# Graph attention and a mixture of experts on one core: rows of mean one, one relu and one mask matmul a turn, the ELU summed on VectorE, and loops written out

## The chip, the core and the metric

The kernel runs on one core of one Trainium2 chip. The metric is the device time of one execution in microseconds; the median of the runs of the kernel before is 719.65 us. TensorE is called PE here (its weight loads PEld), VectorE DVE, ScalarE ACT, GpSimd POOL, SyncE SP.

## The reference

128 graphs of 128 nodes with 128 features each go through a graph attention layer and then a mixture of eight experts, each behind a layer norm and with a residual.

```python
def gnn(feat, adj):
    h = feat @ W
    logits = swap(h @ a_1) + h @ a_2 + (h @ a_12) @ swap(h)
    e = where(adj > 0, leaky_relu(logits, 0.2), -9e15)
    h_prime = softmax(e) @ feat
    return elu(feat @ W_1 + h_prime @ W_2)

def ffn(x):
    H = gelu(x @ W1 + b1)
    probs = softmax(H @ Wg + bg)
    e = argmax(probs)
    return probs[e] * (H @ Wd[e] + bd[e])

x = x + gnn(layernorm(x), adj)
x = x + ffn(layernorm(x))
```

## The kernel before

The program has two parts. **The first part** takes the graphs in 32 groups of four (`NG`, `TPG`). It is a software pipeline of 39 slots: in slot t each engine works for group t (statistics of x), t-1 (normalised rows `fn`, their transpose, the product with `pair`), t-2 (`f2` = fn W_2, logits, leaky relu), t-3 (softmax, attention, the output `hout`), t-4 (ELU and the residual), t-5 (second norm and the hidden layer), t-6 (gate) and t-7 (the row's place in the experts' lists, and its sending to HBM). **The second part** takes the rows back, sorted by expert, in 34 groups: hidden layer, the expert's product (L693), output.

Each engine has its own instruction queue, executed in order; the functions `slot` of each engine write the order down by hand, and semaphores join the engines. `slots` emits the first 12 slots of the first part with constant waits, then a hardware loop (`Fori`) over 20 slots, four a turn, and the last seven again with constants; the second part has 8 slots, a loop of 24 and the rest. In a loop the wait values are computed in registers, and `hold` puts a one-element instruction (`spare`) behind such waits on POOL and DVE.

What the prediction's steps touch, by line:

- POOL, slot: `add` (L402: rowb = ex + rr, the residual sum of group t-4), `send` (L425: four indirect DMAs of group t-7), `power` twice (L390, L392: variance + eps to the power -1/2; first `rowb` for the second norm, then `rstd` for the first), `number` (L411, L413).
- DVE, slot: xn (L1008, waits for the first power), route steps, fn (L906, waits for `rstd`), rr (L979: max(hout, 0) + x), ex (L981: min(exp, 1) - 1), desti (L1090: the rows' addresses, which `send` waits for), vcol (L916, L917: a per-row term of the logits), pr (L968: the softmax's division), xT_lo, f2 (L926, L927), statistics, gate steps.
- PE, slot: f2 with 129 columns (L507), four pairs of a mask product and a logit product (L522, L523), the transposes of pr (L534) and the rest.
- ACT: relu in four instructions with `vcol` as bias (L752), and gT with a bias (L726).
- SP: loads of x and adj, the load of x waiting for rr (`elu_pos`) four groups before.

Of the kernel before, what the change touches and what calls it, by code (L numbers as in the profile page):

```python
# [42 lines left out]


def back(t, by, n_groups):

# [4 lines left out]


def after(eng, sem, g, ago=0, per=1, last=None):


    n = (g.n - ago + 1) * per
    if isinstance(n, int):
        if n <= 0:
            return
        if last is not None:  # L60
            n = min(n, last * per)
    eng.wait_ge(sem, n)


def build(nc, x, adj, g_w, g_a1, g_a2, g_a12, g_w1, g_w2, f_w1, f_b1, f_wg, f_bg, f_wd, f_bd, rows, out):
# [11 lines left out]
    DEPTH1, PEEL1 = 7, 12  # L77
    DEPTH2, PEEL2 = 4, 8

    ctx = ExitStack()  # L80
    with ctx:
# [51 lines left out]
        mv = sb("mv", [P, 2, TPG, 2])  # L133
        ve = sb("ve", [P, 2, TPG])
# [5 lines left out]
        vcol = sb("vcol", [P, 2, TPG])  # L140
# [67 lines left out]
        def bank(b):  # L208
# [26 lines left out]
        def hold(eng, *waits):  # L235


            waits = [w for w in waits if w]
            for s, n in waits:
                eng.wait_ge(s, n)  # L240
            if any(not isinstance(n, int) for _, n in waits):
                one = spare[:, used_spare[0]:used_spare[0] + 1]
                used_spare[0] += 1
                if eng.engine == mybir.EngineType.Pool:
                    nc.gpsimd.tensor_tensor(one, half[0:1, 0:1], half[0:1, 0:1], ALU.add)  # L245
                else:
                    nc.vector.memset(one, 0.0)
# [5 lines left out]
        def of(sem_, g, ago=0, per=1):  # L253

            n = (g.n - ago + 1) * per
            return None if isinstance(n, int) and n <= 0 else (sem_, n)

        def landed(sem_, g, per, ago=0):


            if isinstance(g.n, int):
                n = ((g.n - g.two) // 2 + 1 - ago // 2) * 16 * per
                return (sem_, n) if n > 0 else None
            return (sem_, (g.n + (2 - g.two - ago)) * (8 * per))
# [985 lines left out]
```

## Time and profile before

| | |
|---|---|
| median of three runs | 719.65 us (718.92 to 723.29) |
| the profiled execution | 722.0 us, its span 720.2 us |
| PE busy | 620.5 us, 86% of the span |
| DVE busy | 516.1 us, 72% |
| ACT busy | 462.9 us, 64% |
| POOL busy | 451.1 us, 63% |

Busy time counts instructions on the engine; register work, branches and semaphore waits are not in it. The span falls into the first part (to about 459 us) and the second (from 466 us). A wait is shown in brackets behind the instruction that ended it, with the instruction of another engine that released it.

### The profile page before, as it was taken

What the parts mean: (1) busy time and instruction counts of PE and PEld (TensorE: products, weight loads), DVE (VectorE), ACT (ScalarE), POOL (GpSimd) and SP (SyncE); (2) the same over time, 40 slices, a digit from 0 to 9 for tenths busy, and PEclk for the clock granted to TensorE, in tenths of its full rate; (3) what the DMA queues carried; (4) which work ended last, traced back from release to release, by engine and by line L of the source; (5) the groups of instructions that cost most, each with busy time, mean ns of one, the idle gap of its engine ahead of it and who ended that gap; (6) DMA issues with size and microseconds to landing.
All of it is one profiled execution on the core that took longest, in us unless ns stands there. A gap on an engine that the chain in (4) does not pass through costs nothing.

```text
span 720.2 us, 18264 instructions
## 1 busy us (share of the span) xinstructions
PE 620.5 (86%) x4458; PEld 510.0 (71%) x4459; DVE 516.1 (72%) x2173; ACT 462.9 (64%) x972; POOL 451.1 (63%) x692
## 2 busy tenths in 40 slices
PE   3789989898898898898898885089999999999994
PEld 2667777676676677676676653079889898998993
DVE  4689999888889889889789853445656555565651
ACT  1569989898897888888788974054444444444540
POOL 5134777777777777777777664406555565655566
PEclk9999999999999999999999997589999999999998
DMA  5522121211211212112111000313232222323220
GB/s 136 159 62 67 54 78 57 75 57 49 77 55 53 72 52 69 59 48 77 55 44 52 25 27 24 91 28 84 72 82 69 79 78 68 81 70 80 71 64 29
DMA packets 66302, 47.33 MB, mean 66 GB/s; under 512 B 9143, under 2 KB 60855, under 8 KB 66258
## 3 DMA queue, kind: packets, MB, share of 16 engines
q1 hardware_dynamic: 56626, 29.15, 15.1%
q0 software_dynamic: 8480, 17.13, 7.4%
q10 hardware_dynamic: 1152, 0.54, 0.3%
q8 instruction: 19, 0.31, 0.2%
q14 instruction: 25, 0.20, 0.1%
HBM read 29.13 MB, written 18.17 MB: 66 GB/s over the span
## 4 chain that ended last, share of the span: by engine, by line
PE 35%; POOL 23%; issue 22%; DVE 9%; ACT 1%; POOLq 1%; DMA 1%; SPq 0%; DVEq 0%; ACTq 0%
PE ps L693 15%; POOL rows L425 12%; PE ps L570 6%; PE ps L572 5%; PE ps L571 5%; POOL rowb L392 3%; DVE fn L906 2%; PE ps L662 2%; POOL rstd L392 2%; DVE xn L1008 2%; POOL ve L390 2%; POOL spare L245 2%; POOL out L452 1%; DVE pr L968 1%; DVE ex L981 1%
## 5 line engine op out<-in xcount | busy, mean ns | idle before, releaser
L452 POOL DMA_INDIRECT out<-xb,desti x136 | 133.4, 981 | 50.0 <-issue 49.7
L425 POOL DMA_INDIRECT rows<-rowb,desti x128 | 132.1, 1032 | 43.8 <-issue 35.9
L841 ACT ACTIVATE hT<-ps,b1f 128x512 f32<-128x512 f32 x136 | 89.9, 691 | 88.6 <-PE ps L572 88.2
L693 PE MATMUL ps<-wd,hT 128*128 x1088 | 126.9, 275 | 0.0
L693 PEld LDWEIGHTS ps<-wd,hT 128*128 128x128 f32 x1088 | 124.2, 192 | 0.1
L570 PE MATMUL ps<-xT_hi,w_hi 128*128 128x512 f32 x264 | 116.2, 440 | 8.4 <-ACT xT_hi L781 2.9
L572 PE MATMUL ps<-xT_lo,w_hi 128*128 128x512 f32 x264 | 107.3, 406 | 0.0
L571 PE MATMUL ps<-xT_hi,w_lo 128*128 128x512 f32 x264 | 107.0, 405 | 0.0
L1215 DVE SCALAR_TENSOR_TENSOR xb<-ps,rowb,xb 128x128 f32<-128x128 f32 x136 | 38.3, 344 | 73.5 <-PE ps L693 73.5
L402 POOL TENSOR_TENSOR rowb<-ex,rr 128x512 f32<-128x512 f32 x32 | 46.3, 1447 | 69.6 <-DVE ex L981 40.7
L790 ACT ACTIVATE hT<-ps,b1f 128x512 f32<-128x512 f32 x128 | 82.4, 690 | 3.8 <-PE ps L572 3.3
L570 PEld LDWEIGHTS ps<-xT_hi,w_hi 128*128 128x128 f32 x264 | 51.2, 194 | 25.9 <-issue 8.9
L572 PEld LDWEIGHTS ps<-xT_lo,w_hi 128*128 128x128 f32 x264 | 51.3, 194 | 12.4
L1008 DVE TENSOR_SCALAR xn<-rowb 128x128 f32<-128x128 f32 x128 | 35.6, 341 | 33.2 <-POOL rowb L392 33.2
L752 ACT ACTIVATE relu<-ps,vcol 128x128 f32<-128x128 f32 x128 | 36.6, 368 | 33.9 <-PE ps L523 33.5
L832 ACT CAST xT_hi<-ps 128x512 fp32r<-128x512 f32 x34 | 19.9, 586 | 58.3 <-PE ps L662 58.3
L571 PEld LDWEIGHTS ps<-xT_hi,w_lo 128*128 128x128 f32 x264 | 51.6, 196 | 8.0 <-issue 0.2
L549 PE MATMUL ps<-w1g,fT 128*128 128x128 f32 x256 | 50.1, 278 | 0.0
L550 PE MATMUL ps<-f,pT 128*128 128x128 f32 x256 | 50.0, 277 | 0.0
L764 ACT ACTIVATE pr<-lg,nmax 128x128 f32<-128x128 f32 x128 | 49.4, 390 | 0.0
L449 POOL TENSOR_TENSOR turn<-half 1x1 f32<-1x1 f32 x34 | 6.8, 199 | 67.6 <-DVE xb L1215 67.6
L523 PE MATMUL ps<-fT,gT 128*128 128x128 f32 x256 | 46.5, 303 | 0.0
(152 smaller groups left out, 1445.8 us busy)
## 6 DMA issues: line engine op xcount, KB each, us to landing
rowb<-rows SPq DMA_DIRECT2D x132, 66.0 KB
xb<-x SPq DMA_DIRECT2D x32, 256.0 KB, 2.9
adjb<-adj SPq DMA_DIRECT2D x32, 256.0 KB, 3.3
out<-xb,desti POOLq DMA_INDIRECT x136, 2.3
rows<-rowb,desti POOLq DMA_INDIRECT x128, 2.3
bd_all<-L_ffn_bd SPq DMA_DIRECT2D x1, 512.0 KB, 5.9
rows<-padrow ACTq DMA_DIRECT2D x4, 66.0 KB, 2.0
rows<-padrow SPq DMA_DIRECT2D x4, 66.0 KB, 1.8
```

The lines of the kernel that those rows point to most:

```text
L425: nc.gpsimd.indirect_dma_start(rows[:, :], bass.IndirectOffsetOnAxis(desti[:, g.ring, b:b + 1], 0), rowb[:, g.ring, b, :], None, bounds_ch ...
L452: nc.gpsimd.indirect_dma_start(out_rows[:, :], bass.IndirectOffsetOnAxis(ctok[:, q.ring, b:b + 1], 0), cout[:, q.ring, b, :], None, bounds ...
L549: nc.tensor.matmul(bank(B_H)[:, b, :], fT[:, g.ring, b * P:(b + 1) * P], w1g[:], start=True, stop=False)
L550: m = nc.tensor.matmul(bank(B_H)[:, b, :], pT[:, g.two, b * P:(b + 1) * P], f2[:, g.ring, b, :], start=False, stop=True)
L570: nc.tensor.matmul(acc, w_hi, hi, start=True, stop=False)
L571: nc.tensor.matmul(acc, w_lo, hi, start=False, stop=False)
L572: return nc.tensor.matmul(acc, w_hi, lo, start=False, stop=True)
L693: m = nc.tensor.matmul(bank(B_Y + q.two)[:, b, :], chT[:, q.two, h, b * P:(b + 1) * P], wd[:, bass.ds(w * (NCH * C) + h * C, C)], start=(h ...
L764: nc.scalar.activation(pr[:, g.two, b, :], lg[:, g.two, b, :], ACT.Exp, bias=nmax[:, g.two, b:b + 1], accum_out=psumr[:, g.two, b:b + 1]). ...
L790: nc.scalar.activation(hT[:, g.two, h, :], ps[:, HID_BANK[h], :], ACT.Gelu, bias=b1f[:, h:h + 1]).then_inc(S["hid_ok"], 1)
L841: nc.scalar.activation(chT[:, q.two, h, :], ps[:, C_HID + h, :], ACT.Gelu, bias=b1f[:, h:h + 1]).then_inc(C_["hid"], 1)
L1008: m = V.tensor_scalar(xn2[:, g.two, b, :], rowb[:, g.ring, b, 0:C], rowb[:, g.ring, b, MEAN:MEAN + 1], rowb[:, g.ring, b, RSTD:RSTD + 1], ...
```

## The change

**Rows of mean one.** POOL makes two more small instructions a slot (`shift`): std = ve x rstd, then below = mean - std. fn is (x - below) x rstd, a normalised row plus one. With the weight columns centred in the set-up, the row and column terms of the logits fold into `pair`, so `vcol`, the extra column of w2v and the biases of gT and relu go. w2g carries -1/C, so `hout` stands one lower; the exponent adds 1.0 back.

**One relu, one mask matmul.** ACT's relu covers 512 columns at once; PE's mask product covers 512 columns, followed by four logit products. f2 has 128 columns and is copied by one instruction.

**ELU on DVE.** POOL's `add` and DVE's ex go; DVE's `d_x2` computes min(exp, 1) + rr into rowb.

**Loops written out.** `slots` emits every slot of both parts with constant waits; `spare` and all register arithmetic for waits go.

```diff
-def slots(eng, emit, n_groups, depth, peeled):
-    looped = (n_groups - peeled) // RING * RING
-    for t in range(peeled):
-        emit(Group(t, t))
-    with eng.Fori(peeled // RING, (peeled + looped) // RING) as k:
-        for j in range(RING):
-            emit(Group(k * RING + j, j))
-    for t in range(peeled + looped, n_groups + depth):
-        emit(Group(t, t))
+def slots(emit, n_groups, depth):
+    for t in range(n_groups + depth):
+        emit(t)
...
-            def add(t):
-                g = back(t, 4, NG)
...
-                nc.gpsimd.tensor_tensor(rowb[:, g.ring, :, 0:C], ex[:, g.two], rr[:, g.two],
-                                        ALU.add).then_inc(S["x2_ok"], 1)
+            def shift(t):
+                g = back(t, 0, NG)
...
+                hold(pool, of(S["rstd_ok"], g))
+                nc.gpsimd.tensor_tensor(std[:, g.two], ve[:, g.two], rstd[:, g.two], ALU.mult).then_inc(S["std_ok"], 1)
+                hold(pool, of(S["std_ok"], g))
+                nc.gpsimd.tensor_tensor(below[:, g.two], mv[:, g.two, :, 0], std[:, g.two],
+                                        ALU.subtract).then_inc(S["below_ok"], 1)
...
-            nc.tensor.matmul(ps[:, 1, 256:258], wT[:], a_sb[:], start=True, stop=True)
+            nc.tensor.matmul(ps[:, 1, 128:128 + C], center[:], w1_raw[:], start=True, stop=True)
+            nc.tensor.matmul(ps[:, 1, 256:256 + C], center[:], w2_raw[:], start=True, stop=True)
...
-            nc.tensor.matmul(ps[:, 2, 0:C], wT[:], a12wT[:], start=True, stop=True).then_inc(setup_pe, 1)
+            nc.tensor.matmul(ps[:, 2, 0:C], wT[:], a12wT[:], start=True, stop=False)
+            nc.tensor.matmul(ps[:, 2, 0:C], a1_all[:], wT[:], start=False, stop=False)
+            nc.tensor.matmul(ps[:, 2, 0:C], wT[:], a2_all[:], start=False, stop=True).then_inc(setup_pe, 1)
...
-                for b in range(TPG):
-                    m = nc.scalar.activation(relu[:, g.two, b, :], bank(B_L)[:, b, :], ACT.Relu,
-                                             bias=vcol[:, g.two, b:b + 1], scale=1.0 - SLOPE)
+                nc.scalar.activation(relu[:, g.two], bank(B_L), ACT.Relu,
+                                     scale=1.0 - SLOPE).then_inc(S["relu_ok"], 1)
...
-                after(dve, S["rstd_ok"], g)
+                after(dve, S["below_ok"], g)
...
-                V.scalar_tensor_tensor(rr[:, g.two], bank(B_H), 0.0, xb[:, g.ring], ALU.max,
+                V.scalar_tensor_tensor(rr[:, g.two], bank(B_H), -1.0, xb[:, g.ring], ALU.max,
                                        ALU.add).then_inc(S["elu_pos"], 1)
-                V.tensor_scalar(ex[:, g.two], ex[:, g.two], 1.0, -1.0, ALU.min, ALU.add).then_inc(S["elu_neg"], 1)
+            def d_x2(t):
+                g = back(t, 4, NG)
...
+                plain(dve, landed(sent[g.two], g, TPG, RING))
+                after(dve, S["elu_pos"], g)
+                V.scalar_tensor_tensor(rowb[:, g.ring, :, 0:C], ex[:, g.two], 1.0, rr[:, g.two], ALU.min,
+                                       ALU.add).then_inc(S["x2_ok"], 1)
```

POOL in a slot of the first part, before, from the loop (L245 is the spare instruction):

```order
L402 TENSOR_TENSOR rowb<-ex,rr 128x4x128 [waits sent1,elu_neg,elu_pos]
L245 TENSOR_TENSOR spare<-half 1x1 [waits tok_ok,rstd2_ok,sent0,prob_ok,desti_ok]
L425 DMA rows<-rowb,desti 132224x132 x4
L245 TENSOR_TENSOR spare<-half 1x1 [waits stats2]
L390 TENSOR_SCALAR ve<-rowb 128x4
L240 REGISTER_ALU [waits var_eps2]
L245 TENSOR_TENSOR spare<-half 1x1 [waits xn_ok]
L392 TENSOR_TENSOR rowb<-ve,half 128x4
```

POOL in the same slot of the changed kernel, where L359 and L361 are the powers, L369 and L371 the shift, and L394 the sends:

```order
L394 DMA rows<-rowb,desti 132224x132 [waits tok_ok,rstd2_ok,sent0,prob_ok,desti_ok]
L394 DMA rows<-rowb,desti 132224x132 x3
L359 TENSOR_SCALAR ve<-rowb 128x4 [waits stats2]
L361 TENSOR_TENSOR rowb<-ve,half 128x4 [waits xn_ok,var_eps2]
L359 TENSOR_SCALAR ve<-mv 128x4 [waits stats]
L361 TENSOR_TENSOR rstd<-ve,half 128x4 [waits fn_ok,var_eps]
L369 TENSOR_TENSOR std<-ve,rstd 128x4 [waits rstd_ok]
L371 TENSOR_TENSOR below<-mv,std 128x4 [waits std_ok]
```

The sends now stand first and wait for desti directly; the 512-column sum is gone, and two small instructions stand behind rstd.

DVE between fn and f2 in a slot, before (an unrolled slot):

```order
L1087 TENSOR_REDUCE dest<-pos 128x4 [waits pos_hot]
L1069 RECIPROCAL rowb<-gs 128x4 [waits gs_ok]
L979 SCALAR_TENSOR_TENSOR rr<-ps,xb 128x512 [waits expm,x2_ok,hout_ps]
L981 TENSOR_SCALAR ex<-ex 128x512
L1090 CAST desti<-dest 128x4 [waits dest_ok]
L961 RECIPROCAL rsum<-psumr 128x4 [waits probs]
L916 TENSOR_SCALAR vcol<-ps 128x3 [waits relu_ok,f2_ps]
L917 TENSOR_SCALAR vcol<-ps 128x1
L968 TENSOR_TENSOR pr<-pr,rsum 128x512 [waits rsum_ok]
```

DVE at the same place of the changed kernel (L944 is x2, L924 pr):

```order
L1051 TENSOR_REDUCE dest<-pos 128x4 [waits pos_hot]
L1033 RECIPROCAL rowb<-gs 128x4 [waits gs_ok]
L935 SCALAR_TENSOR_TENSOR rr<-ps,xb 128x512 [waits expm,x2_ok,hout_ps]
L1054 CAST desti<-dest 128x4 [waits dest_ok]
L944 SCALAR_TENSOR_TENSOR rowb<-ex,rr 128x4x128 [waits elu_pos,sent1]
L917 RECIPROCAL rsum<-psumr 128x4 [waits probs]
L924 TENSOR_TENSOR pr<-pr,rsum 128x512 [waits rsum_ok]
```

desti now follows rr directly, x2 has taken the place of ex one row later, and the two vcol rows ahead of pr are gone.

## Rows read from the trace of the kernel before

**Rows 1.** Busy us by stage: window, length, PE, PEld, DVE, ACT, POOL, clock, DMA.

```profile
67.00:116.00 49.00, 45.89 (x359) 36.16 (x358) 47.13 (x206) 44.06 (x101) 35.70 (x45) 1.00 0.22 66
```

**Rows 2.** Timeline, POOL, one unrolled slot: start us, length us, instruction [idle before <-releaser].

```profile
91.29 1.27 POOL L402 TENSOR_TENSOR rowb<-ex,rr 128x512 f32<-128x512 f32 x1 [1.91 <-DVE rr L979]
92.72 1.36 POOL L425 DMA_INDIRECT rows<-rowb,desti  x1 [0.17 <-issue]
...
99.81 0.22 POOL L390 TENSOR_SCALAR ve<-mv 128x4 f32<-128x4 f32 x1
100.11 1.04 POOL L392 TENSOR_TENSOR rstd<-ve,half 128x4 f32<-128x4 f32 x1
...
103.61 1.26 POOL L402 TENSOR_TENSOR rowb<-ex,rr 128x512 f32<-128x512 f32 x1 [1.91 <-DVE rr L979]
```

**Rows 3.** Timeline, POOL's adds of slots 7 and 32; then the loop's spare line.

```profile
66.91 1.29 POOL L402 TENSOR_TENSOR rowb<-ex,rr 128x512 f32<-128x512 f32 x1 [3.65 <-DVE ex L981]
...
390.98 1.26 POOL L402 TENSOR_TENSOR rowb<-ex,rr 128x512 f32<-128x512 f32 x1 [1.63 <-DVE rr L979]
...
L245 POOL TENSOR_TENSOR spare<-half x140: 182/183/652, 129.8 to 389.0; 1x1 f32<-1x1 f32 x140
```

**Rows 4.** Timeline, DVE, one unrolled slot.

```profile
95.95 0.83 DVE L887 BATCH_NORM_STATS2 bn<-xb 128x6 f32<-128x128 f32 x4
...
99.85 1.11 DVE L1008 TENSOR_SCALAR xn<-rowb 128x128 f32<-128x128 f32 x4 [0.50 <-POOL rowb L392]
...
101.28 1.11 DVE L906 TENSOR_SCALAR fn<-xb,mv,rstd 128x128 f32<-128x128 f32 x4
...
102.48 0.66 DVE L979 SCALAR_TENSOR_TENSOR rr<-ps,xb 128x512 f32<-128x512 f32 x1
103.06 0.42 DVE L981 TENSOR_SCALAR ex<-ex 128x512 f32<-128x512 f32 x1
103.39 0.16 DVE L1090 CAST desti<-dest 128x4 int32<-128x4 f32 x1
...
103.55 0.13 DVE L916 TENSOR_SCALAR vcol<-ps 128x3 f32<-128x3 f32 x1
...
103.67 1.76 DVE L968 TENSOR_TENSOR pr<-pr,rsum 128x512 f32<-128x512 f32 x1
```

**Rows 5.** Timeline, DVE, pr in the fill, where POOL has no add yet.

```profile
26.59 0.69 DVE L968 TENSOR_TENSOR pr<-pr,rsum 128x512 f32<-128x512 f32 x1
```

**Rows 6.** Timeline, the drain: DVE's desti, POOL's first and last send of that slot.

```profile
446.75 0.17 DVE L1090 CAST desti<-dest 128x4 int32<-128x4 f32 x1
...
447.71 1.07 POOL L425 DMA_INDIRECT rows<-rowb,desti  x1 [5.59 <-DVE desti L1090]
...
451.64 1.00 POOL L425 DMA_INDIRECT rows<-rowb,desti  x1 [0.30 <-issue]
```

**Rows 7.** Timeline, PE, one unrolled slot: first mask product, next step, transposes of pr.

```profile
102.57 0.22 PE L522 MATMUL ps<-maskb,far 128*128 128x128 bf16 x1
...
103.90 0.60 PE L484 MATMUL ps<-ident,fn 128*128 128x128 f32 x4
...
105.48 0.66 PE L534 MATMUL ps<-ident,pr 128*128 128x128 f32 x4 [0.98 <-DVE pr L968]
```

**Rows 8.** Chain of work that ended last, second part: start us, us, what.

```profile
500.53 3.57 PE ps L693 x32
507.36 3.57 PE ps L693 x32
...
689.11 3.57 PE ps L693 x32
```

**Rows 9.** SP's load of x in the unrolled slot; landing of the loop's loads.

```profile
103.17 0.37 SPq L316 DMA_DIRECT2D xb<-x  x1
...
DMA to landing us min/median/max: 2.7/2.9/4.0
```

**Rows 10.** Timeline, DVE, the last step of the weights' set-up.

```profile
9.81 0.29 DVE L864 COPY pair<-ps 128x128 f32<-128x128 f32 x1 [0.88 <-PE ps L473]
```

More of the change, by code:

```diff
@@ L133, in build @@
         mv = sb("mv", [P, 2, TPG, 2])
+        std = sb("std", [P, 2, TPG])
+        below = sb("below", [P, 2, TPG])
         ve = sb("ve", [P, 2, TPG])
@@ L235, in hold @@
         def hold(eng, *waits):
[L238 to L247, printed above, removed]
+            for wait in waits:
+                plain(eng, wait)
         def plain(eng, wait):
@@ L255, in of @@
             n = (g.n - ago + 1) * per
-            return None if isinstance(n, int) and n <= 0 else (sem_, n)
+            return (sem_, n) if n > 0 else None
         def landed(sem_, g, per, ago=0):
[L261 to L264, printed above, removed]
+            n = ((g.n - g.two) // 2 + 1 - ago // 2) * 16 * per
+            return (sem_, n) if n > 0 else None
         block = ctx.enter_context(nc.Block())
@@ L336, in load_rows @@
                 after(sp, C_["out"], q, RING)
-                for b in range(TPG // 2 if isinstance(q.n, int) and q.n < 2 else TPG):
+                for b in range(TPG // 2 if q.n < 2 else TPG):
                     r = sp.value_load(row_tab[0:1, bass.ds(q.n * TPG + b, 1)], min_val=0, max_val=NE * REGION)
                     sp.dma_start(crow[:, q.ring, b, :], rows[bass.ds(r, P), :]).then_inc(rows_in[q.ring], 16)
-            slots(sp, load_rows, NQ, 0, PEEL2)
+            slots(load_rows, NQ, 0)
             for i in range(2):
@@ L435, in slot @@
                       lambda g: rstd[:, g.two], "rstd_ok", "fn_ok")
+                shift(t)
                 number(t)
-            slots(pool, slot, NG, DEPTH1, PEEL1)
+            slots(slot, NG, DEPTH1)
             def send_out(t):
@@ L501, in t_f2 @@
                 n = (g.n - 4) * NCH + 3
-                if not (isinstance(n, int) and n <= 0):
+                if n > 0:
                     pe.wait_ge(S["hid_ok"], n)
-                after(pe, S["pos_ok"], g, 5)
-                after(pe, S["carried"], g, 5)
                 for b in range(TPG):
-                    m = nc.tensor.matmul(ps_f2[:, b, :] if b < F2_IN else ps_f2b[:, 0, :],
-                                         fT[:, g.ring, b * P:(b + 1) * P], w2v[:], start=True, stop=True)
+                    m = nc.tensor.matmul(bank(B_F2)[:, b, :], fT[:, g.ring, b * P:(b + 1) * P], w2g[:],
+                                         start=True, stop=True)
                 m.then_inc(S["f2_ps"], 1)
@@ L585, in t_hid @@
                     n = g.n * NCH + (0, -2, -2, 1)[h]
-                    if not (isinstance(n, int) and n <= 0):
+                    if n > 0:
                         pe.wait_ge(S["hid_ok"], n)
@@ L623, in t_rank @@
                 after(pe, S["carried"], g, 1)
-                after(pe, S["f2_ok"], g, -4, last=NG)
                 for b in range(TPG):
@@ L647, in slot @@
                 t_rank(t)
-            slots(pe, slot, NG, DEPTH1, PEEL1)
+            slots(slot, NG, DEPTH1)
             pe.wait_ge(wd_tab_ok, 1)
@@ L671, in c_hid @@
                 n = q.n * NCH + h - (NCH - 1)
-                if not (isinstance(n, int) and n <= 0):
+                if n > 0:
                     pe.wait_ge(C_["hid"], n)
@@ L725, in a_gT @@
                 after(act, S["lg_ps"], g, 2)
[L726 removed]
+                nc.scalar.copy(gT[:, g.two], ps[:, B_G, :]).then_inc(S["gT_ok"], 1)
             def a_pT(t):
@@ L772, in a_expm @@
                 after(act, S["x2_ok"], g, 2)
-                nc.scalar.activation(ex[:, g.two], bank(B_H), ACT.Exp).then_inc(S["expm"], 1)
+                nc.scalar.activation(ex[:, g.two], bank(B_H), ACT.Exp, bias=1.0).then_inc(S["expm"], 1)
             def a_xT(t):
@@ L813, in slot @@
                 a_gelu(t, (2, 3))
-            slots(act, slot, NG, DEPTH1, PEEL1)
+            slots(slot, NG, DEPTH1)
             pad(act, range(1, NE, 2))
@@ L1132, in slot @@
                 d_gate(t, 6)
-            slots(dve, slot, NG, DEPTH1, PEEL1)
+            slots(slot, NG, DEPTH1)
             done = [0]
```

161 lines of the change are left out of this document (66 added, 95 removed).

## The prediction

> **What bounds the kernel now.** I read the windows by stage first, then the timeline of one slot of the first part on POOL, DVE and PE, then the chain of the second part. From 67 to 116 us four engines are each busy for 73 to 96% of the stage [rows 1], so a share does not name the limit; the waits inside one slot do. The slot is the unit: 39 of them run, each handling a group of four graphs at seven depths.
>
> On POOL a slot begins with the 128x512 add at 91.29 and the next add is at 103.61: 12.32 us [rows 2]. The add itself stood idle for DVE first (1.91 us). DVE in the same slot waits once, 0.50 us, for POOL's rowb (the second 1/sqrt) before xn at 99.85, then runs xn, fn, rr, ex without a gap, and ex is what POOL's add waits for [rows 2, 4]. So one loop closes: POOL add, four sends, powers, then DVE xn to ex, then POOL's next add. PE idles 0.98 us in that slot, for pr [rows 7]. That is the unrolled start of the program. Inside the loop of instructions the same slot is longer: from the add of slot 7 at 66.91 to that of slot 32 at 390.98 there are 324.07 us, five unrolled slots and twenty looped ones, so a looped one takes (324.07 - 5 x 12.32)/20 = 13.12 us [rows 3]; the loop has 140 one-element "spare" instructions of 0.18 us on POOL [rows 3], seven a slot, each on the path just named.
>
> The second part is PE: L693 starts 6.83 us apart in its unrolled slots (500.53, 507.36), and from 507.36 to 689.11 it needs 181.75 us for 26 slots, 6.99 each [rows 8].
>
> **The change part by part.**
>
> *Loops written out.* The price is in this trace, since both forms run in it. First part: 13.12 - 12.32 = 0.80 us for each of 20 slots, 16 us. Second part: 181.75 - 26 x 6.83 = 4.2 us. I take both whole. Lower bound: none of the second part (0), if what is lost there is not the loop's.
>
> *The add from POOL to DVE.* POOL loses it, and DVE loses ex (103.06 to 103.39, 0.33 us) and gains x2. With no add in front, the first send starts 0.96 us after desti starts (446.75 to 447.71, in the drain, where POOL has no add) and the last send, 4.90 us after the first, starts at 451.64 and is 1.00 long, so the sends end 5.89 us after desti starts [rows 6].
>
> x2 is a 128x512 instruction with both inputs in SBUF, as pr is. pr takes 1.76 us at 103.67, where POOL's add began 0.06 us before it, and 0.69 us at 26.59, where POOL has no add [rows 2, 4, 5]. So the add costs pr 1.07 us in each slot, and both this and the add go. For x2 I take the free price, 0.69, less the 0.08 by which a row overlaps the next (rr is 0.66 long, ex starts 0.58 after it): 0.61 us. Upper bound 1.76.
>
> *Mean-one rows.* POOL gains two 128x4 instructions after rstd; a dependent 128x4 pair stands 0.30 us apart (ve 99.81, rstd 100.11) [rows 2], so 0.62 us with the end, and fn now waits for the second. vcol goes: two instructions, 0.12 us (103.55 to 103.67) [rows 4].
>
> *One relu, one mask matmul.* ACT saves three instruction starts, but waits for lg in every slot, so I count nothing. PE: four mask and product pairs take 102.57 to 103.90, 1.33 us [rows 7]; the columns stay the same and three changes of operand go, so between 0 and 0.2 us; I take 0.15.
>
> Now the three engines that can set the new slot:
>
> - DVE: 12.32 - 0.50 (its wait) - 1.07 - 0.33 - 0.12 + 0.61, and 0.2 for two waits on its own results that vcol and ex used to fill (x2 on rr, pr on rsum): 11.1 us.
> - The loop through POOL: 5.89 (desti to the end of the sends) + 2 x 1.34 (each ve 0.30 and its power 1.04) + 0.62 (shift) + 1.20 (fn to rr, 101.28 to 102.48) + 0.58 (rr to desti, as rr to ex) = 11.0 us [rows 2, 4, 6].
> - PE: 12.32 - 0.98 - 0.15 = 11.2 us.
>
> Three limits within 0.2 us, each feeding the next, will not all run without a gap; I take 11.4 us a slot, with 11.1 and, from the rivals below, 12.2 as bounds. From the add at 66.91 to that at 390.98 there are 25 slots and 324.07 us [rows 3]; 25 x 11.4 = 285.0, so 39.1 us are saved (16 of them by the loop, 23 by the rest).
>
> *Set-up, fill, drain.* The set-up now has more steps before pair, which stands at 9.81 [rows 10]: one more load ahead of the first transposes, five small DVE steps and four matmuls of 128 columns. I take 2.5 us more, bounds 1 and 3.5. In return the four fill slots and three drain slots lose the add or pr's loss too: between 0 and 1.2 us each, I take 4 us in all. Net -1.5.
>
> *Sum.* 722.0 (the profiled execution; its span is 720.2 and 1.8 lie around it) - 39.1 - 4.2 - 1.5 = 677.2. The median of the runs shown is 2.35 below the profiled one, 719.65: 674.9, so 675.
>
> **The rivals.**
>
> 1. *The stall moves to the first send.* The trace has it on a small scale: behind an add, the first send took 1.36 us (92.72 to 94.08, 0.97 us after pr's end at 103.67 + 1.76 - 12.32 = 93.11), and where no pr runs beside it 1.07 [rows 2, 6]. After the change x2 and pr, both with two SBUF inputs, run from 0.1 to 1.8 us after desti, and the send wants to start at 0.96. If it is held until pr ends, the loop through POOL grows by 0.7 to 11.7 us; if instead pr waits for the send (some 1.0 of its 1.07), DVE grows to 12.1. Slot 11.7 to 12.2: 682 to 695. Against it: in that row only the send's start is late, so a send that is under way before pr may neither lose nor cost anything. The Trainium skill (SBUF — State Buffer, Who interferes with whom) says that a DVE instruction with two SBUF inputs contends with a GpSimd instruction that reads SBUF, the later one waiting for all of the earlier. The 1.76 against 0.69 agrees. By that rule alone x2 and pr would hold any send that reads its offsets from SBUF, and the sum would be the 682 of this rival.
>
> 2. *Only the loop pays.* What leaves POOL comes back as fn's wait for the second shift instruction, and the slot stays at 12.32: 25 x 12.32 = 308.0, 16.1 saved, 4.2 in the second part: 699. For it: fn starts at 101.28, only 0.13 behind the end of rstd, so every tenth that the shift adds is seen [rows 2, 4]. Against it: the loop through POOL is summed with the shift in it and is 11.0.
>
> 3. *Slower: x comes too late.* SP issues the load of x when rr is done (103.17, 0.69 after rr starts, 0.37 long), and it lands 2.9 us later, at most 4.0 in the loop [rows 9]. DVE reads it at 95.95, 5.79 us after that slot's rr (102.48 - 12.32) [rows 4]. DVE gets there 0.7 us earlier after the change: 5.1 us, against 4.0 for a median landing and 5.1 for the worst. The queue stalls DVE if landings grow, and only landings of 6.1 us in every slot would give slots of 13.5 and 727 us (2.9 + 1.1 of slack + 2.1). Nothing in the loop shows such a landing.
>
> 4. *Better than summed.* Slots of 11.1 and a drain that gains its full 1.2 each: 662 to 667.
>
> **How the numbers follow.** Forecast (slot 11.2 to 11.5, 668 to 680): 0.50. Rival 1 (682 to 695): 0.22. Rival 2 (about 699): 0.10. Rival 3 (727 and more): 0.03. Rival 4: 0.15. The predicted time is that of the likeliest, 675. The range from 662 to 695 holds the forecast and rivals 1 and 4, and leaves out rival 2, rival 3 and a little below. About 1% is what a measurement of this kernel can tell from no change. Every case but rival 3 ends more than 1% below: faster 0.95; the same 0.02 (a slot of 13.2 or so from a landing in between); slower 0.03.
>
> **What would show it.** Slots of 11.2 to 11.5 us between first sends; pr at 0.69 us and no POOL instruction of 512 columns; DVE with almost no wait, POOL waiting for desti; the first send about 0.96 us after desti and 1.07 long (rival 1: 1.36 or more, or pr near 1.7); fn waiting for below under 0.3 us (rival 2: over 1); no wait of bn on x (rival 3); L693 6.83 apart throughout. The prediction falls if the slot is 12 or more, or if the second part keeps its 6.99.

## The result, and the profile after

The changed kernel takes 669.3 us (median of 4 runs, 668.36 to 670.63) against 719.8 us (median of 4, 718.92 to 723.29): ratio 0.929, 95% interval 0.926 to 0.932. The forecast was 675. The profiled execution took 669.1, its span 667.4.

Two lines of the page after: busy time by engine, and the shares of the chain that ended last.

```profile
PE 600.3 (90%) x4338; PEld 498.4 (75%) x4368; DVE 503.4 (75%) x2041; ACT 439.8 (66%) x876; POOL 387.7 (58%) x585
...
PE 46%; ACT 17%; DVE 17%; issue 13%; POOL 4%; DMA 1%; SPq 1%; POOLq 0%; ACTq 0%; DVEq 0%
```

One slot of the kernel after, all engines, timeline (start us, length us, instruction, idle before it and its releaser):

```profile
199.13 0.19 DVE L1030 TENSOR_REDUCE gs<-ge 128x4 f32<-128x32 f32 x1
199.41 1.11 DVE L873 TENSOR_SCALAR fn<-xb,below,rstd 128x128 f32<-128x128 f32 x4
200.62 0.65 DVE L935 SCALAR_TENSOR_TENSOR rr<-ps,xb 128x512 f32<-128x512 f32 x1
201.20 0.15 DVE L1054 CAST desti<-dest 128x4 int32<-128x4 f32 x1
201.38 0.69 DVE L944 SCALAR_TENSOR_TENSOR rowb<-ex,rr 128x512 f32<-128x512 f32 x1
...
202.16 1.10 POOL L394 DMA_INDIRECT rows<-rowb,desti  x1 [2.37 <-DVE desti L1054]
202.19 0.69 DVE L924 TENSOR_TENSOR pr<-pr,rsum 128x512 f32<-128x512 f32 x1
...
202.81 0.68 DVE L983 TENSOR_TENSOR xT_lo<-ps,xT_hi 128x512 fp32r<-128x512 f32 x1
...
202.94 0.66 PE L502 MATMUL ps<-ident,pr 128*128 128x128 f32 x4
...
203.58 0.47 PE L536 MATMUL ps<-xT_hi,w_hi 128*128 128x512 f32 x1
...
204.60 1.28 ACT L752 ACT_TABLE_LOAD   x1 [0.38 <-PE ps L538]
...
207.11 0.25 POOL L359 TENSOR_SCALAR ve<-rowb 128x4 f32<-128x4 f32 x1
...
208.82 1.28 ACT L761 ACT_TABLE_LOAD   x1
...
210.04 0.20 POOL L369 TENSOR_TENSOR std<-ve,rstd 128x4 f32<-128x4 f32 x1
...
210.12 0.23 ACT L761 ACTIVATE ge<-gd 128x32 f32<-128x32 f32 x1
210.32 0.20 POOL L371 TENSOR_TENSOR below<-mv,std 128x4 f32<-128x4 f32 x1
210.38 0.19 DVE L1030 TENSOR_REDUCE gs<-ge 128x4 f32<-128x32 f32 x1
210.65 1.11 DVE L873 TENSOR_SCALAR fn<-xb,below,rstd 128x128 f32<-128x128 f32 x4
```

The slot is the distance of the two gs, 11.25 us, and it repeats to 0.02 us through the middle of the first part; before it was 12.32 written out and 13.12 in the loop [rows 2, 3]. pr takes 0.69 instead of 1.76 [rows 4], the new sum (rowb out of ex and rr, called x2 here as in the prediction) also 0.69. DVE no longer waits for POOL in these rows, as it did for 0.50 us ahead of xn [rows 4]; POOL still waits for DVE, 2.37 us for desti in place of 1.91 for rr [rows 2].

Two rounds close in these rows, that is, chains of instructions through several engines that come back to their own start one slot later. The experiments turn on them. **POOL's round**: first send (202.16) to the end of below (210.52) 8.36, then at least 0.04 to fn, fn to rr 1.21, rr to the next first send 1.55: 11.16 us. **The gelu round**: gs, fn, rr, x2, pr and xT_lo on DVE (gs to xT_lo 3.68 us, 0.62 of it behind pr), the first hidden products on PE (L536 and on), a table load, four gelus, another table load and ge on ACT, and back to gs: 11.25 us. The hidden products stand behind the transposes of pr in PE's order and wait for xT_lo; the two come at the same time here (203.60 and 203.49), and run 7 tells them apart. gs starts 0.03 us after ge ends (210.35, 210.38), so this round is tight.

The stage [rows 1], the chain of the second part [rows 8], the set-up [rows 10] and the load of x [rows 9] after the change (windows, chain of waits, timeline, tile rows):

```profile
67.00:116.00 49.00, 47.40 (x351) 36.91 (x355) 46.86 (x205) 44.05 (x93) 33.19 (x51) 1.00 0.26 79
```

```profile
459.23 3.57 PE ps L658 x32
...
636.32 3.57 PE ps L658 x32
```

```profile
12.81 0.29 DVE L834 COPY pair<-ps 128x128 f32<-128x128 f32 x1 [1.74 <-PE ps L445]
```

```profile
DMA to landing us min/median/max: 2.7/2.9/5.1
```

PE's busy time in the stage rose from 45.89 to 47.40 of 49 us. The second part's groups stand (636.32 - 459.23)/26 = 6.81 us apart, and the set-up ends 3.0 us later.

### The profile page after: what moved, and what is told of

Its sections match the earlier page's. It is cut to its first block, busy times and chain, and to the rows that moved or that the text cites. A ratio compares the mean times of both kernels' runs of the same rounds, so it can differ in the third digit from the quotient of the medians.

```text
span 667.4 us, 16712 instructions
## 1 busy us (share of the span) xinstructions
PE 600.3 (90%) x4338; PEld 498.4 (75%) x4368; DVE 503.4 (75%) x2041; ACT 439.8 (66%) x876; POOL 387.7 (58%) x585
## 4 chain that ended last, share of the span: by engine, by line
PE 46%; ACT 17%; DVE 17%; issue 13%; POOL 4%; DMA 1%; SPq 1%; POOLq 0%; ACTq 0%; DVEq 0%
PE ps L658 17%; ACT hT L752 8%; PE ps L536 7%; PE ps L538 6%; PE ps L537 6%; DVE fn L873 4%; ACT L761 4%; DVE pr L924 3%; ACT L752 3%; PE ps L502 3%; DVE rowb L944 3%; DVE rr L935 2%; PE ps L627 2%; POOL rows L394 2%; POOL out L421 1%
## 5 line engine op out<-in xcount | busy, mean ns | idle before, releaser
L394 POOL DMA_INDIRECT rows<-rowb,desti x128 | 129.0, 1008 | 112.1 <-DVE desti L1054 80.8
L803 ACT ACTIVATE hT<-ps,b1f 128x512 f32<-128x512 f32 x136 | 88.7, 691 | 85.2 <-PE ps L538 85.2
L536 PE MATMUL ps<-xT_hi,w_hi 128*128 128x512 f32 x264 | 114.7, 434 | 6.8 <-ACT xT_hi L743 2.9
L537 PE MATMUL ps<-xT_hi,w_lo 128*128 128x512 f32 x264 | 105.4, 399 | 0.0
L538 PE MATMUL ps<-xT_lo,w_hi 128*128 128x512 f32 x264 | 105.3, 399 | 0.0
L752 ACT ACTIVATE hT<-ps,b1f 128x512 f32<-128x512 f32 x128 | 81.5, 695 | 0.9 <-PE ps L538 0.5
L536 PEld LDWEIGHTS ps<-xT_hi,w_hi 128*128 128x128 f32 x264 | 50.6, 192 | 22.6 <-issue 5.7
L1136 DVE TENSOR_SCALAR xn<-rowb 128x128 f32<-128x128 f32 x136 | 38.9, 351 | 7.2 <-DMA rowb<-rows 7.2
L515 PEld LDWEIGHTS ps<-w1g,fT 128*128 128x128 f32 x256 | 41.2, 191 | 3.7 <-issue 1.0
L1147 DVE TENSOR_TENSOR xT_lo<-ps,xT_hi 128x512 fp32r<-128x512 f32 x34 | 23.5, 692 | 25.4 <-PE ps L627 14.8
```

Source lines behind the costliest of these rows:

```text
L394: nc.gpsimd.indirect_dma_start(rows[:, :], bass.IndirectOffsetOnAxis(desti[:, g.ring, b:b + 1], 0), rowb[:, g.ring, b, :], None, bounds_ch ...
L515: nc.tensor.matmul(bank(B_H)[:, b, :], fT[:, g.ring, b * P:(b + 1) * P], w1g[:], start=True, stop=False)
L536: nc.tensor.matmul(acc, w_hi, hi, start=True, stop=False)
L537: nc.tensor.matmul(acc, w_lo, hi, start=False, stop=False)
L538: return nc.tensor.matmul(acc, w_hi, lo, start=False, stop=True)
L752: nc.scalar.activation(hT[:, g.two, h, :], ps[:, HID_BANK[h], :], ACT.Gelu, bias=b1f[:, h:h + 1]).then_inc(S["hid_ok"], 1)
```

## The experiments

In all of them "slot" is the mean distance of rr over the 25 slots from slot 7 to slot 32, the stretch that the prediction counted: 12.96 us before (324.07 in all), 11.29 after (282.14; 11.255 without the first of them, 12.05). Times are medians; the kernel before, measured beside each, took 719 to 721 us. "gs to pr" and the like are distances between the starts of two instructions.

**1. The first loop alone.** In the kernel before, PEEL1 covers all 32 groups; the loop of no turns is left out.

```diff
-    DEPTH1, PEEL1 = 7, 12
+    DEPTH1, PEEL1 = 7, NG
```

> The kernel before, with only the first part's loop written out with constant waits (all 32 groups ahead of the rest; the second part keeps its loop, the residual add stays on POOL). Theory of the sum: the 20 looped slots fall from 13.12 to the 12.32 us that the unrolled slots took before, -16.0 us, so 703 to 705 us; pr stays at 1.76 us where the add runs, the second part stays at 6.99 us a group. Rival (the gap between looped and unrolled slots was only partly the loop's): slots of 12.6 to 13.0, 707 to 717 us.

Measured: 703.4 us (700.3 to 703.8), slot 12.22. As summed: 16.8 us came from writing out this loop alone (its spare instructions, register work and branches go together; they were not told apart).

**2. The add back on POOL**, in the kernel after.

```diff
 # DVE, behind rr; x2 removed
+                V.tensor_scalar(ex[:, g.two], ex[:, g.two], 1.0, None, ALU.min).then_inc(S["elu_neg"], 1)
 # POOL, ahead of the sends
+                nc.gpsimd.tensor_tensor(rowb[:, g.ring, :, 0:C], ex[:, g.two], rr[:, g.two],
+                                        ALU.add).then_inc(S["x2_ok"], 1)
```

> The kernel after, with the residual add put back on POOL (ex clamped on VectorE in place as before, the sum on POOL ahead of the sends). VectorE issues 0.27 us less a slot (0.42 for the clamp in place of 0.69 for x2). Theory of the prediction: the add holds pr back again (1.75 in place of 0.69) and POOL's round of waits and sends gets 1.27 longer, slot 12.1 to 12.5, so 690 to 700 us. Rival (the add itself cost nothing, the loop and the matmul and relu edits gave everything): slot 11.2 to 11.3, 667 to 671 us.

Timeline of one slot of this run:

```profile
204.91 1.12 DVE L884 TENSOR_SCALAR fn<-xb,below,rstd 128x128 f32<-128x128 f32 x4 [0.38 <-POOL below L371]
...
207.26 1.26 POOL L381 TENSOR_TENSOR rowb<-ex,rr 128x512 f32<-128x512 f32 x1 [1.92 <-DVE rr L946]
...
207.31 1.76 DVE L935 TENSOR_TENSOR pr<-pr,rsum 128x512 f32<-128x512 f32 x1
...
208.69 1.36 POOL L404 DMA_INDIRECT rows<-rowb,desti  x1 [0.17 <-issue]
```

712.8 us, slot 12.73: 43 us over the kernel after, above the expected 690 to 700, and slower than run 1, which lacks all other edits. pr is back at 1.76, and fn waits for below, so POOL's round sets the slot. In the middle slots the first send comes 2.56 us after rr in place of 1.55, and from it to the end of below there are 8.79 in place of 8.36 (the send is 0.26 longer, ve behind the sends some 0.3): 8.79 + 0.04 + 1.21 + 2.56 = 12.60, and the median slot is 12.64; two slots of 13.4 lift the mean. The expectation had counted the add's 1.27 alone. Run 1, with the add but without the shift, has 12.22, and from its first send to the end of rstd 8.23: the shift, which costs nothing visible in the kernel after, is paid here.

**3 and 4. POOL's time or contention.** The kernel after with one idle POOL instruction a slot ahead of the sends, once a sum of two SBUF operands, once a memset.

```diff
+                after(pool, S["elu_pos"], g)
+                nc.gpsimd.tensor_tensor(idle_out[:, g.two], idle_in[:], idle_in[:], ALU.add)   # run 3
+                nc.gpsimd.memset(idle_out[:, g.two], 0.0)                                      # run 4
```

> The kernel after, plus one POOL instruction a slot that belongs to nothing: a sum of 512 columns of an own SBUF buffer into another, placed where the add stood (ahead of the sends, released by rr). Nothing waits for it but POOL's sends. Theory (contention): x2 and pr stretch beside it, pr to 1.7 or x2 to 1.7, so VectorE gets 0.8 to 1.1 longer a slot and the slot goes to 12.0 to 12.4: 687 to 698 us. Rival (POOL's time counts, not contention): pr and x2 stay at 0.69; POOL has 2.4 us of waits a slot to put it in, so slot 11.25 and 668 to 672 us.

> As the run with POOL's sum of 512 columns, but a memset of 512 columns at the same place: POOL only writes, it reads nothing. If any POOL instruction on SBUF holds back VectorE's instruction on two SBUF operands, pr or x2 stretches by the memset's length (0.5 to 1.1) and the slot goes to 11.7 to 12.4, 680 to 698 us. If it takes POOL's reads, pr and x2 stay at 0.69 and the time at 668 to 672 us.

Timeline of run 3, then of run 4:

```profile
212.58 1.04 POOL L386 TENSOR_TENSOR idle_out<-idle_in 128x512 f32<-128x512 f32 x1 [1.95 <-DVE rr L950]
...
212.60 1.57 DVE L959 SCALAR_TENSOR_TENSOR rowb<-ex,rr 128x512 f32<-128x512 f32 x1
...
214.29 0.69 DVE L939 TENSOR_TENSOR pr<-pr,rsum 128x512 f32<-128x512 f32 x1
```

```profile
209.42 0.53 POOL L386 MEMSET idle_out<- 128x512 f32 x1 [1.51 <-DVE rr L950]
209.46 0.69 DVE L959 SCALAR_TENSOR_TENSOR rowb<-ex,rr 128x512 f32<-128x512 f32 x1
...
210.27 0.69 DVE L939 TENSOR_TENSOR pr<-pr,rsum 128x512 f32<-128x512 f32 x1
210.35 1.60 POOL L408 DMA_INDIRECT rows<-rowb,desti  x1 [0.41 <-issue]
...
215.79 0.73 POOL L364 TENSOR_SCALAR ve<-rowb 128x4 f32<-128x4 f32 x1
...
215.90 0.42 DVE L917 TENSOR_SCALAR maskb<-adjb 128x512 bf16<-128x512 int32 x1
```

Run 3: 697.0 us, slot 12.13. x2, beside the reading POOL instruction, takes 1.57 in place of 0.69, and the slot grows by 12.13 - 11.255 = 0.88, the same amount: contention is shown as a cost of its own, on an instruction that was not there before the change. Run 4: x2 and pr keep 0.69 beside the memset. The Trainium skill (SBUF — State Buffer, Who interferes with whom) says that a DVE instruction with two SBUF inputs contends with a GpSimd instruction that reads SBUF, not with one that only writes; both runs agree.

But run 4 still took 689.6 us, slot 12.02, where I had expected 668 to 672. Both of its theories fail, since the slack that I read from POOL's 2.4 us of waiting isn't slack: the wait lies inside POOL's round, which has 11.255 - 11.16 = 0.09 us to spare. The memset sends POOL's first send 0.1 us later, and 0.08 us behind pr's start it takes 1.60 in place of 1.10. Together that gives 11.8. The rest is ve, the small POOL instruction behind the sends: it takes 0.24 to 0.81 us in this run, in place of 0.25, and the slots vary with it, 11.70 where ve takes 0.24, 11.9 at 0.54, 12.12 at 0.73, 12.17 at 0.8.

**5 and 6. desti ahead of fn.** The order of DVE in the kernel after, and the same with run 4's memset.

```diff
                 d_route(t, 1)
+                d_prob(t, 1)
+                d_route(t, 2)
+                d_route(t, 3)
                 d_norm(t)
-                d_route(t, 2)
-                d_prob(t, 1)
                 d_elu(t)
-                d_route(t, 3)
```

> The kernel after, with dest and desti computed ahead of fn instead of behind it (the reciprocal of the gate sum ahead of dest), so that POOL's sends no longer wait for fn and rr. Theory A (POOL's round sets the slot of 11.255 us: first send to below's end 8.36, below to fn 0.13, fn to rr 1.21, rr to the next first send 1.55, sum 11.25): the round gets about 1.7 us shorter, and the slot falls to the next limit, VectorE's 10.9 busy or TensorE, 10.95 to 11.15 us: 662 to 667 us. Theory B (the round through VectorE, TensorE and ScalarE, or VectorE's own order, sets it): 11.2 to 11.35, 668 to 672 us; the sends start 1.7 us earlier in the slot, and POOL only waits longer behind them.

> POOL's extra memset of 512 columns a slot (the run that took 689.6 us at slots of about 12.0), together with dest and desti ahead of fn. If that run was slow because the memset lengthened POOL's round of sends, powers, fn, rr and sends, the slot falls to within 0.3 of the kernel after: 11.2 to 11.55, 668 to 677 us. If the memset costs in another way (VectorE or the sends held back by its writes), the slot stays at 11.8 to 12.1: 684 to 692 us.

Run 5, timeline:

```profile
202.09 0.19 DVE L1030 TENSOR_REDUCE gs<-ge 128x4 f32<-128x32 f32 x1
...
203.68 1.21 POOL L394 DMA_INDIRECT rows<-rowb,desti  x1 [2.25 <-DVE desti L1054]
...
205.41 0.69 DVE L924 TENSOR_TENSOR pr<-pr,rsum 128x512 f32<-128x512 f32 x1
```

675.5 us, slot 11.51: theory A is wrong, POOL's round is not what holds the kernel after. The time is above theory B's 668 to 672 too. The sends start 1.7 us earlier against rr, fn waits for nothing, and the slot is 0.26 longer. So is gs to pr: 3.32 in place of 3.06, because dest and desti no longer fill the waits between dependent instructions. Run 6 (687.5 us, slot 11.84) does not part its two cases: the memset itself waits for rr, so the sends behind it could not come earlier. In its rows POOL's round sets the slot, with a first send of 1.60 and ve at 0.73.

**7. x2 behind pr**, to shorten gs to pr by 0.6.

```diff
-                d_x2(t)
                 d_probs(t)
                 d_probs_n(t)
+                d_x2(t)
```

> The kernel after, with the sum x2 moved behind pr on VectorE, so that pr ends 0.61 us earlier in its slot and the sum of the row 0.8 us later. Theory A (POOL's round sets the slot): 11.25 still, 667.5 to 671 us. Theory B (the round from pr over TensorE's transposes, the four gelus, the gate exponential and back to fn and rr sets it): that round is 0.6 shorter, slot 10.95 to 11.15, 662 to 667 us.

```profile
204.99 1.12 DVE L873 TENSOR_SCALAR fn<-xb,below,rstd 128x128 f32<-128x128 f32 x4 [0.37 <-POOL below L371]
...
207.05 0.69 DVE L924 TENSOR_TENSOR pr<-pr,rsum 128x512 f32<-128x512 f32 x1
207.66 0.68 DVE L944 SCALAR_TENSOR_TENSOR rowb<-ex,rr 128x512 f32<-128x512 f32 x1
207.75 1.58 POOL L394 DMA_INDIRECT rows<-rowb,desti  x1 [2.33 <-DVE desti L1054]
207.80 0.66 PE L502 MATMUL ps<-ident,pr 128*128 128x128 f32 x4
...
208.26 0.68 DVE L983 TENSOR_TENSOR xT_lo<-ps,xT_hi 128x512 fp32r<-128x512 f32 x1
...
209.05 0.47 PE L536 MATMUL ps<-xT_hi,w_hi 128*128 128x512 f32 x1 [0.59 <-issue]
```

687.7 us, slot 11.83, against both theories. The first send now starts 0.09 us behind x2's start and takes 1.57 to 1.58 in every slot of the middle, ve behind it up to 0.74; POOL's round grows and fn waits for below. This is rival 1 of the prediction, in the kernel after missed by 0.03 us. Theory B has a second fault: the gelu round did not get shorter. xT_lo now stands behind x2, and the first hidden product starts 0.11 us after xT_lo ends (208.94, 209.05), though the transposes of pr ended at 208.46. So that round passes through xT_lo and not through the transposes; gs to xT_lo is 4.03 us, and so even without the late send the slot would be about 11.6, an estimate from 4.03, the 7.54 us from xT_lo to the end of ge, and 0.03.

**8. The relu and the mask matmuls in fours again.**

```diff
-                nc.tensor.matmul(ps[:, B_L, :], far[:], maskb[:, g.two].rearrange("p t c -> p (t c)"), start=True, stop=False)
                 for b in range(TPG):
+                    nc.tensor.matmul(bank(B_L)[:, b, :], far[:], maskb[:, g.two, b, :], start=True, stop=False)
...
-                nc.scalar.activation(relu[:, g.two], bank(B_L), ACT.Relu,
-                                     scale=1.0 - SLOPE).then_inc(S["relu_ok"], 1)
+                for b in range(TPG):
+                    m = nc.scalar.activation(relu[:, g.two, b, :], bank(B_L)[:, b, :], ACT.Relu,
+                                             scale=1.0 - SLOPE)
+                m.then_inc(S["relu_ok"], 1)
```

> The kernel after, with the one relu and the one mask matmul of a turn undone: four relus of 128 columns and four pairs of mask and product matmuls, as before the change. ScalarE issues 0.4 to 0.6 us more a slot (four of 0.27 or so in place of one of 0.60), TensorE about the same. Theory A (POOL's round sets the slot, ScalarE is 92% busy and off it): slot 11.25 to 11.35, 668 to 672 us. Theory B (ScalarE lies in the round that sets the slot): 11.5 to 11.8, 675 to 683 us.

672.0 us (ratio to before 0.930 to 0.935, beside 0.926 to 0.932), slot 11.29 and, in the middle, 11.25: the same. The medians differ by 2.7 us, with intervals that overlap, and none of it is in the steady slots. PE is busy 269.2 of 270 us from 70 to 340, against 264.6: it only fills its wait for pr, which falls from 9.8 to 2.8 us. ACT lies in the gelu round, and yet the longer relu costs nothing, because relu stands ahead of that round's part of ACT: the first table load waits for PE in any case, 5.6 us in this window in place of 9.2.

**9 and 10. gs behind fn, and tiles of fn between the route's steps.** Run 10 also has rsum ahead of x2.

```diff
-                d_prob(t, 0)
+                d_norm(t, 0)                # now one tile of fn a call
                 d_route(t, 1)
-                d_norm(t)
+                d_norm(t, 1)
                 d_route(t, 2)
-                d_prob(t, 1)
+                d_norm(t, 2)
+                d_route(t, 3)
+                d_norm(t, 3)
+                d_prob(t, 0)
                 d_elu(t)
-                d_route(t, 3)
+                d_prob(t, 1)
                 d_x2(t)
```

> The kernel after, with VectorE's order around fn changed in two ways at once: dest and desti stand between the four tiles of fn (each fills the wait between two small dependent instructions), so POOL's round of sends loses about 0.8 us; and the sum gs of the gate exponentials stands behind fn in place of ahead of it, so ScalarE's gate exponential may come 1.2 us later without holding VectorE. Theory (two rounds stand at 11.17 to 11.26 us side by side: POOL's, and the one from gs over pr, TensorE's transposes and products, ScalarE's gelus and table loads to the gate exponential and back to gs, and the run with desti ahead of fn got 0.27 slower since its gs to pr grew from 3.05 to 3.32): with both relaxed the slot falls to VectorE's or TensorE's own work, 11.0 to 11.15: 663 to 667 us. Rival (VectorE's or TensorE's work sets 11.255 already): no change, 668.5 to 671 us. Third (the sends, now earlier, start beside x2 and pr and get longer, 1.6 in place of 1.1 for the first): 11.2 to 11.5, 669 to 676 us.

> The kernel with the new order of VectorE around fn, and rsum (the reciprocal of the softmax sums) ahead of x2 in place of between x2 and pr, where VectorE stood 0.2 us between two dependent instructions. If VectorE's order sets the slot there, it gets 0.1 to 0.15 shorter: 10.9 to 11.05, 660 to 664 us. If TensorE's work or ScalarE's exponentials set it, it stays within 0.05 of the run without this edit.

Run 9, then run 10:

```profile
201.90 0.35 DVE L873 TENSOR_SCALAR fn<-xb,below,rstd 128x128 f32<-128x128 f32 x1 [0.24 <-POOL below L371]
...
204.97 0.75 DVE L925 TENSOR_TENSOR pr<-pr,rsum 128x512 f32<-128x512 f32 x1
205.00 1.11 POOL L394 DMA_INDIRECT rows<-rowb,desti  x1 [2.66 <-DVE rowb L1034]
```

```profile
208.38 0.35 DVE L873 TENSOR_SCALAR fn<-xb,below,rstd 128x128 f32<-128x128 f32 x1 [0.67 <-POOL below L371]
...
211.24 0.68 DVE L925 TENSOR_TENSOR pr<-pr,rsum 128x512 f32<-128x512 f32 x1
211.54 1.37 POOL L394 DMA_INDIRECT rows<-rowb,desti  x1 [2.72 <-DVE rowb L1034]
```

676.9 and 692.0 us, slots 11.48 and 12.05; both expectations missed (run 9 stands at the edge of its third range, but its first send is not longer). I had overlooked that the sends also wait for the reciprocal of gs, so moving gs back moved the sends back: the releaser in the rows is rowb L1034, not desti. With the gelu round relaxed (gs now starts 1.5 us after ge), POOL's sets the slot: 8.31 + 0.04 + 1.47 (fn to rr) + 1.63 (rr to send) = 11.45 in run 9. Run 10 differs by one instruction's place only; pr starts 0.3 us before the send instead of 0.03, the send takes 1.37, ve behind the sends 0.24 to 0.79, and the slot is 0.57 longer.

**11. The add alone.** Run 1's kernel with the add moved to DVE as its own instruction behind the clamp; everything else as before.

```diff
-                add(t)                    # POOL
+                d_x2(t)                   # DVE, behind desti: rowb = ex + rr
```

> The kernel before with its first loop written out (703.4 us, slots of 12.2), and the residual add moved to VectorE as an instruction of its own behind the clamp; weights, relus, masks, rows and the second part's loop stay as before. Theory (the add on POOL is what held the slot: it stretched pr by 1.07 and lengthened POOL's round by 1.43): VectorE's order gives 12.14 - 1.08 - 0.32 + 0.61 = 11.35, the round over pr and ScalarE's gelus 11.26 + 0.25 = 11.5, so slot 11.4 to 11.6, 684 to 690 us. Rival (mean one, centred weights and the single relu are what the slot needed): slot 11.9 or more, 696 us or more.

```profile
204.10 0.19 DVE L1065 TENSOR_REDUCE gs<-ge 128x4 f32<-128x32 f32 x1 [0.21 <-ACT ge L788]
...
207.53 0.69 DVE L957 TENSOR_TENSOR pr<-pr,rsum 128x512 f32<-128x512 f32 x1
```

688.3 us, slot 11.71 in place of 12.22; the time lies in the expected range, the slot 0.1 above it. gs waits for ge, so the gelu round holds it, with 3.43 from gs to pr: clamp, vcol and x2 lie between.

**12. Both rounds cut.** gs stays ahead of fn, the reciprocal, dest and desti go between its tiles, rsum ahead of x2.

```diff
                 d_prob(t, 0)
                 d_route(t, 1)
-                d_norm(t)
+                d_norm(t, 0)
+                d_prob(t, 1)
                 d_route(t, 2)
-                d_prob(t, 1)
+                d_norm(t, 1)
+                d_route(t, 3)
+                d_norm(t, 2)
+                d_norm(t, 3)
                 d_elu(t)
-                d_route(t, 3)
+                d_probs(t)
                 d_x2(t)
-                d_probs(t)
```

> The kernel after, with another order of VectorE around fn: gs, carry, pos2, first tile of fn, reciprocal of gs, dest, second tile, desti, third and fourth tile, rr, rsum, x2, pr. Here both reciprocal and desti, on which POOL's first send waits, come ahead of rr, and the tiles of fn fill the waits between the small dependent instructions. POOL's round: 8.36 + 0.04 + 0.70 (fn to desti) + 0.97 = 10.1; the round from gs over pr and ScalarE back to gs: gs to pr 2.8 to 2.9 in place of 3.06, so 11.0 to 11.1. Theory (the two rounds, and nothing else, hold the slot at 11.255): slot 11.0 to 11.1, 663 to 667 us, and VectorE waits neither for below nor for rowb. Rival (TensorE's or VectorE's own work holds it): 11.2 to 11.3, 668 to 671 us. Third (the earlier sends fall beside x2 and pr and one side is stretched): 11.3 or more, 672 us or more.

Timeline, and the window from 70 to 340 us (PE, PEld, DVE, ACT, POOL, clock, DMA, GB/s):

```profile
208.29 0.19 DVE L1031 TENSOR_REDUCE gs<-ge 128x4 f32<-128x32 f32 x1
...
211.22 0.68 DVE L925 TENSOR_TENSOR pr<-pr,rsum 128x512 f32<-128x512 f32 x1
```

```profile
70.00:340.00 270.00, 269.95 (x2062) 211.40 (x2061) 262.67 (x1173) 251.39 (x534) 189.49 (x293) 1.00 0.24 73
```

Slot 11.11, at the upper end of what was expected, with gs to pr at 2.93. PE counts as busy throughout the window, but that does not make it the limit: its weight loads still wait for pr in each of the 24 slots there, 5.6 us in all. The whole kernel is at 667.8 us (ratio 0.924 to 0.929), just above the expected range and not told apart from the kernel after: 4.4 us are won in the 25 slots, and fill and drain give back 2.6.

Set side by side, the two rounds account for the kernel after and for runs 2 to 12. All figures are medians over 19 slots in the middle. POOL's round is first send to the end of below, 0.04, fn to rr, and rr to the next first send (in run 11, without a shift, rstd stands for below). The gelu round is gs to xT_lo, xT_lo to the end of ge, and 0.03. Its second piece is 7.54 to 7.55 in all these runs (7.64 in run 11), so the rest of the round, PE and ACT, does not change; only gs to xT_lo does (xT_lo starts 0.60 to 0.68 us behind pr, but 1.68 in run 2 and 1.21 in run 7).

| run | POOL's round | gs to xT_lo | gelu round | slot |
|---|---|---|---|---|
| after | 11.14 | 3.68 | 11.25 | 11.26 |
| 2 | 12.60 | 4.84 | 12.42 | 12.64 |
| 3 | 11.73 | 4.54 | 12.13 | 12.13 |
| 4 | 12.12 | 4.16 | 11.74 | 12.11 |
| 5 | 9.64 | 3.94 | 11.51 | 11.51 |
| 6 | 11.96 | 4.00 | 11.57 | 11.95 |
| 7 | 11.78 | 4.03 | 11.60 | 11.78 |
| 8 | 11.11 | 3.68 | 11.25 | 11.25 |
| 9 | 11.45 | 2.37 | 9.94 | 11.44 |
| 10 | 11.98 | 2.09 | 9.67 | 11.98 |
| 11 | 10.93 | 4.03 | 11.70 | 11.70 |
| 12 | 10.31 | 3.53 | 11.11 | 11.11 |

In each line the slot is the longer of the two rounds, to 0.04 us. Where the gelu round is the longer (the kernel after, runs 3, 5, 8, 11 and 12), the slot follows the length of that stretch of DVE one to one. Run 1 does not come out as well: both rounds sum to 12.05 there, and its median slot is 12.14.

## Why the prediction was right, and where it was off

**Loops.** The 16 us of the first part are shown (run 1: 16.8). The second part was not run alone; in the trace 31 of its 33 steps, the last two left out, take 211.1 instead of 215.9 us, 4.8 less, beside the 4.2 of the sum [rows 8].

**The add.** Right in direction and mechanism: pr's 1.07 us were the contention (run 3 makes it again on x2, run 2 on pr), x2 costs the free 0.69, and the first send starts 0.96 us after desti as in the drain of before [rows 6]. Run 11 has 0.51 us a slot from the add alone, 0.4 more come with the other edits, 0.36 of it in gs to pr, which loses the clamp (now part of x2) and vcol. The other 0.09 lies between xT_lo and ge, on PE or ACT. Centred rows, which take vcol away, were not run alone.

**The shift and POOL's round.** The shift was priced at 0.62 us on POOL and takes 0.48 (210.04 to 210.52), and rstd ahead of it takes 1.18 in place of 1.04. The round came out near the sum (11.0 predicted, 11.16 from the rows after), but one of its terms was right by luck. The sum priced both powers at 1.34 us. In the slot of [rows 2] the first took 1.87, from 97.94 to 99.81, since its ve took three times as long:

```profile
97.94 0.73 POOL L390 TENSOR_SCALAR ve<-rowb 128x4 f32<-128x4 f32 x1
```

In the kernel after ve takes 0.25 (207.11); in runs 2, 4, 6, 7 and 10 it is long again. Rival 2 is out: fn does not wait, it starts 0.13 us behind below's end, where runs that POOL's round holds have 0.04.

**The slot of 11.4: the step that failed.** I had three limits of 11.0 to 11.2 and added 0.2 us since they "will not all run without a gap". No such 0.2 shows: the slot repeats to 0.02 us. The limit that holds it is a fourth, the gelu round, that I didn't sum: I counted nothing for ACT, looking at its starts only, though its table loads and gelus stand between xT_lo and ge. It gives 11.255. That it came out only 0.06 us above the largest limit that I did sum, and so inside the range, is luck; nothing in the sum bounds it. The 25 slots save 41.9 us instead of 39.1. PE's own limit, 11.2 in the sum, is at most the 11.11 of run 12.

**Set-up, fill and drain: mis-sized.** Predicted -1.5 net. By first and last rr and the first group of the second part: the first rr comes 1.7 us later (pair 3.0 later, 2.5 predicted), fill 2.7 shorter, drain 3.4 shorter, and from the last rr to the second part another 1.7 less, which I hadn't counted: -6.1. This last stretch is 53.2 to 56.4 us long in the other traces, so its 1.7 is not shown to come from the change. With the second part these explain the profiled execution's 669.1 beside the 677.2 of the sum: 2.8 (slots) + 4.6 (here) + 0.6 (second part) = 8.0 of 8.1 us.

**Rival 1** did not happen, for the reason that I gave against it (a send under way before pr neither loses nor costs anything), but by luck: nothing in the sum put the send ahead of pr. It starts 0.02 to 0.03 us before it in every slot of the middle. Run 7 put x2 0.09 us ahead of it and paid 0.54 us a slot; run 10 put pr 0.3 ahead and paid 0.57 over run 9. **Rival 3** is out: the longest landing is 5.1 us, 3.7 from 45 us on, and no slot in the middle waits for x.

## What to carry to other kernels

When one wait is taken out of a software pipeline, write down every round that returns to its own start a slot later, through all engines, with its sum. An engine's wait inside such a round is not slack, and an instruction that fills the wait between two dependent ones is part of its length. A cheap elementwise step on the engine with idle time can cost more than it relieves: here 1.3 us of work on POOL cost 1.4 us a slot, as the difference of run 2 and the kernel after shows. And where an instruction stands within some 0.1 us of one on another engine that can hold it, a small shift of the schedule can cost half a microsecond a slot, as in runs 4, 7 and 10; read the order of the two in the trace before counting on it.

## What the runs showed of the hardware

A send with offsets in SBUF waits for a DVE instruction with two SBUF inputs that started 0.07 us or more before it. At 0.03 to 0.04 us it does not, and the DVE instruction loses 0.06 instead. First sends, over some 20 slots of each run:

| the send starts | run | send, us | DVE instruction, us |
|---|---|---|---|
| 0.03 ahead of pr | after | 1.10 | 0.69 |
| 0.03 to 0.04 behind pr's start | 9 | 1.10 | 0.75 |
| 0.07 to 0.10 behind the start of pr or x2 | 4, 6, 7 | 1.57 to 1.61 | 0.69 |
| 0.3 behind pr's start, 0.38 of pr left | 10 | 1.37 | 0.68 |
| 0.39 before the end of a stretched pr | 1 | 1.36 | 1.77 |

Each late send loses about what is left of the DVE instruction less 0.1 us. The other way round nothing is lost: pr keeps 0.69 when it starts 0.03 us behind a send, and so does x2 0.40 us behind one in run 12. The Trainium skill (SBUF — State Buffer, Who interferes with whom) says, of DVE instructions in its 2-port modes, that who issues first gets the shared ports for the whole instruction. These rows fit that in one direction only, since a send that comes first does not hold pr. In the same place the Trainium skill infers that tensor_tensor does not stall the descriptors of a DMA that GpSimd issues; the rows of pr in runs 4 and 10 speak against that for indirect sends.

POOL's 128x4 ve after the sends took 0.53 to 0.81 us in place of 0.25 in most slots of runs 1, 2, 4, 6, 7 and 10. In nearly all slots of these runs DVE's maskb starts 0.08 to 0.13 us after it; a few of them keep 0.24 all the same. In the middle of the kernel after and of runs 3, 5, 8, 9, 11 and 12, where maskb starts elsewhere, ve takes 0.22 to 0.29. No run moved maskb, so that maskb is the cause is not shown.
